# Attention with styled weights: where VectorE's demodulation quarter and GpSimd's scaled values stand

### What does this kernel compute?

```python
x = x * s1[:, None, :]                       # the "styled x"
x = (x - mu) * rsqrt(var + EPS_IN)
q_dc, k_dc, v_dc = [rsqrt(einsum('oi,bi->bo', w**2, s1**2) + EPS_DM) for w in (q_w, k_w, v_w)]
w_dc, u_dc       = [rsqrt(einsum('oi,bi->bo', w**2, s2**2) + EPS_DM) for w in (w_w, u_w)]
q, k = (x @ q_w.T) * q_dc, (x @ k_w.T) * k_dc
v = (x @ v_w.T) * v_dc * s2                  # the "scaled values", also the skip
out = softmax(q k^T * scale) v               # per head
x = x_in + (out @ w_w.T) * w_dc + (v @ u_w.T) * u_dc
```

### What was edited?

VectorE's list: in groups 2 to 5 of layer 0 the demodulation piece moves from ahead of the next group's maximum to behind it. GpSimd's list: the scaled values wait, besides what they waited for, until VectorE has written the styled x of the body in which they run; the first scaling and the last two have no such wait.

```diff
-            def skip_values(n, l, g):
+            def skip_values(n, l, g, styled):
                 pl.wait_ge(v_r, n * 2 + 2)
                 pl.wait_ge(tab_r, l * 2 + 2)
+                if styled:
+                    pl.wait_ge(xs_r, n + 3)
                 pl.tensor_tensor(vsc[...], vTd[...], vs_t[...], ALU.mult).then_inc(vs_r, 1)
 
-            def body(it, g, after):
+            def body(it, g, after, last=False):
...
                 if after:
-                    skip_values(it + 1, *after)
+                    skip_values(it + 1, *after, not last)
 
-            skip_values(0, 0, 0)
+            skip_values(0, 0, 0, False)
...
-                    body(l * G + g, g, (n // G, n % G) if n < AT else None)
+                    body(l * G + g, g, (n // G, n % G) if n < AT else None, n + 2 >= AT)
...
                 out_of(it, l, g, 0)
+                if one:
+                    largest(it + 1, 0)
                 if l == 0 and g in (2, 3, 4, 5):
                     demodulation_piece(1, g - 2)
-                if one:
-                    largest(it + 1, 0)
                 out_of(it, l, g, 1)
```

### Where does the old version spend its time?

How to read it: one execution, slowest core, us unless ns; L and a number is a source line. 1 busy time by engine, 2 the same in 40 slices (tenths; PEclk the granted TensorE clock), 3 DMA queues, 4 the chain that set the end, 5 groups by cost and what they waited for, 6 DMA issues and landing times. The chain is left out here.

```text
span 1780.7 us, 43798 instructions
## 1 busy us (share of the span) xinstructions
PE 1680.3 (94%) x14852; PEld 750.7 (42%) x14852; DVE 1609.2 (90%) x2492; ACT 1306.8 (73%) x2213; POOL 685.2 (38%) x702
## 2 busy tenths in 40 slices
PE   7999999999999999789999999999998899999998
PEld 3555555555554555332222224445553322222244
DVE  5899999899877999989999997679999999999975
ACT  5655566565646999889999992079998899999910
POOL 0233233323332223557676550012235576756400
PEclk9999999999999999899999999999998999999999
DMA  4000000000002444544545667524446445456678
GB/s 163 2 1 0 1 1 32 2 1 0 1 1 87 172 152 165 192 146 138 183 149 190 226 187 236 190 87 172 174 145 204 141 150 178 145 195 195 188 232 272
DMA packets 126456, 226.85 MB, mean 127 GB/s; under 512 B 35620, under 2 KB 61220, under 8 KB 117540
## 3 DMA queue, kind: packets, MB, share of 16 engines
q1 hardware_dynamic: 125912, 223.51, 38.1%
q10 hardware_dynamic: 432, 1.84, 0.3%
HBM read 141.95 MB, written 83.36 MB: 127 GB/s over the span
## 5 line engine op out<-in xcount | busy, mean ns | idle before, releaser
L1062 ACT ACTIVATE R<-q,Ast 128x512 f32<-128x512 f32 x1016 | 632.9, 709 | 34.4 <-DVE q L2084 32.1
L2084 DVE SCALAR_TENSOR_TENSOR q<-R,PS 128x512 f32<-128x512 f32 x1008 | 610.6, 680 | 9.4 <-ACT R L1062 6.4
L627 POOL TENSOR_TENSOR Uw<-Ub,rowmask 96x512 bf16<-96x512 bf16 x256 | 335.5, 1345 | 144.0 <-PE PS L1509 131.8
L1509 PE MATMUL PS<-xq,Uw 97*128 97x512 bf16 x1024 | 326.6, 391 | 46.8 <-DVE q L2084 37.4
L1526 PE MATMUL PS<-q,Wy 128*32 128x512 f32 x2016 | 280.1, 611 | 0.4 <-DVE q L2084 0.4
L1509 PEld LDWEIGHTS PS<-xq,Uw 97*128 97x128 bf16 x1024 | 84.6, 97 | 363.5 <-DVE q L2084 271.1
L1177 PE MATMUL PS<-X,Win 128*128 (+1 forms) x456 | 213.6, 606 | 0.1
L1078 PE MATMUL PS<-xn,Wl 128*128 128x512 f32 x384 | 188.0, 614 | 0.7 <-DVE xn L1648 0.7
L548 POOL TENSOR_TENSOR ex<-ex,rs 128x1024 f32<-128x1024 f32 x32 | 77.5, 2423 | 203.2 <-DVE rs L1671 203.2
L1766 DVE SCALAR_TENSOR_TENSOR acc<-xp,Wc,acc 128x512 f32<-128x512 f32 x192 | 134.6, 749 | 2.6 <-DVE eC L1888 0.2
L1177 PEld LDWEIGHTS PS<-X,Win 128*128 128x128 f32 x456 | 82.6, 191 | 92.1 <-issue 91.3
(11 more groups left out here) (183 smaller groups left out, 2630.9 us busy)
## 6 DMA issues: line engine op xcount, KB each, us to landing
xq<-xpart_d SPq DMA_DIRECT2D x384, 192.0 KB
sg_d<-sg SPq DMA_DIRECT2D x16, 1024.0 KB, 5.2
xn_d<-z SPq DMA_DIRECT2D x16, 1024.0 KB, 3.9
y_d<-ys SPq DMA_DIRECT2D x64, 256.0 KB, 3.9
xnp<-xn_d SPq DMA_DIRECT2D x16, 1024.0 KB, 8.2
sgp<-sg_d SPq DMA_DIRECT2D x16, 1024.0 KB, 11.7
xpart_d<-xh SPq DMA_DIRECT2D x16, 512.0 KB, 2.9
xpart_d<-xmi SPq DMA_DIRECT2D x16, 512.0 KB, 3.7
```

Of the source, the lines that this page charges most:

```text
L627: pl.tensor_tensor(Uw[0:XROWS, h, w, :, :, :], Ub[0:XROWS, w, 0:N, ds(s0, CH)].rearrange("p n t -> p t n").unsqueeze(2).broadcast_to([XROW ...
L1062: act.activation((end if end and (h, t) == (1, CH - 1) else R)[:, w, :], q[:, t % 2, w, :], ACT.Relu, scale=Ast[:, h, w, t:t + 1], bias=CL ...
L1509: pe.matmul(PS[:, w, :], Uw[0:KROWS, h, w, t, :, :].rearrange("p b n -> p (b n)"), xq[0:KROWS, hb, w, s8 % XT, :], start=True, stop=True). ...
L2084: v.scalar_tensor_tensor(out=q[:, s8 % 2, w, :], in0=R[:, w, :], scalar=2 * CLIP, in1=PS[:, w, :], op0=ALU.min, op1=ALU.subtract).then_inc ...
```

### What were the times without the change?

| | us |
|---|---|
| median of 3 runs | 1785.19 (1783.34 to 1785.89) |
| profiled execution, its time | 1782.5 |
| span of the profile | 1780.7 |
| first to last scaling of the values | 36.9 to 504.4 |
| VectorE busy over the span | 1609.2 (90%) |
| TensorE busy over the span | 1680.3 (94%) |
| GpSimd busy over the span | 685.2 (38%) |
| VectorE from 95 to 470, idle before L1658 (maximum, 24 of them), for TensorE's scores | 12.1 |
| the same, before L1668 (sum, 24 of them), for ScalarE's exponential | 2.0 |

### Faster or slower?

New time over old: 0.9963, so close to no change.

The changed kernel took 1779.0 us as a median of 5 runs (1776.78 to 1779.33), against 1785.19 us (1783.34 to 1786.42, 5 runs) before: ratio 0.9963, 95% interval 0.9948 to 0.9977. Its profiled execution took 1779.33 us with a span of 1777.5 us, 3.2 us less than the span before. The other numbers are from the two traces.

What follows compares the result with a forecast made beforehand. In attention groups with a quarter, TensorE and VectorE wait for each other in turn, so VectorE's lateness is passed on. Four groups at 1.0 us give 4.0 us off 1785.19: 1781.2 us, range 1779.6 to 1784.2.

Steps and rivals of the forecast that it cites:

- The collisions: Attention groups with a quarter: GpSimd's t delays the quarter, its scaled values delay styled x; together they make up 1.7 us.
- What the place of the quarter is worth: Quarter behind the maximum: rest delayed 0.75 us, 0.25 less than now; alone, styled x at 134.4 still meets the scaled values.
- 1.0 of 1.35 us for each group: VectorE's sum waits for the exponential, so each of four quarter groups gains 1.0 of 1.35 us, 4.0 us in all.
- The plain groups: Attention groups without a quarter: the wait moves the scaled values' end by about 0.3 us; their reader comes long after.
- The way to a slower kernel: The 0.3 us in some 13 groups reach TensorE through GpSimd's next product, costing 4 us and more: about 1786 us; slower 0.05.
- from 4.0 us in the attention part to the time of the whole: Whole kernel: four groups' 4.0 us gives 1781.2 us, range 1779.6 to 1784.2; chance 0.58 faster by over 0.2%.

### Why was the prediction right in its mechanism and its time was off?

**The main cause.** In the four groups of attention that hold a quarter of the demodulation, VectorE's styled x (a product of two tensors in on-chip memory, 128x1024) began while GpSimd wrote its scaled values: at 134.65 us, beside a product of GpSimd from 133.99 to 135.90. It took 2.32 us in place of 1.22, and of these 1.1 us about 0.8 reached the next group. The new wait makes GpSimd begin second and lets it find VectorE done. With this wait alone a group with one of the first three quarters fell from 32.10 to 31.32 us and the attention part, from GpSimd's product at 108 us to its last one, became 3.3 us shorter; with both edits it became 4.1 us shorter, in two separate executions (4.11 and 4.12). These 4.1 us are the part of the measured 6.2 that the change is shown to cause.

**The collisions.** The prediction read two of them from the ends of instructions: the quarter ended 0.7 us behind GpSimd's sum of residual and skip, and the styled x 1.1 us behind GpSimd's scaled values, each by about the time it needs when alone. This was right: free of GpSimd the quarter took 0.81 us (estimate 0.8; before 2.71) and the styled x 1.22. The section "Who interferes with whom" of the Trainium skill's page "SBUF — State Buffer" says that a VectorE instruction with two inputs in SBUF contends with a GpSimd instruction that reads SBUF, that the one that issues second is blocked fully, and that a reduction never is. The traces agree in both directions: GpSimd's scaled values took 2.68 us when the styled x had begun 0.3 us ahead of them, 1.90 when it was over, and VectorE's sum, a reduction, took 2.29 us right beside them and 2.28 where GpSimd was idle.

**What the place of the quarter is worth.** The prediction said that the move of the quarter behind the maximum would alone gain 0.25 us up to the styled x and lose it there again. With the quarter moved and no wait the attention part kept its length (0.01 us), although VectorE's idle time ahead of the maximum came back (1.58 us) and the quarter's instruction lost 1.9 us. The styled x took 2.55 us, since GpSimd's product ended when it always did. Only with the wait does the move bring its 0.8 us, over all four groups.

**1.0 of 1.35 us for each group.** The two edits together take 0.25 and 1.1 us out of VectorE's list, and the prediction counted 1.0 us of them for each of the four groups, because the sum over the exponentials then waits for ScalarE. This was right for the first three: such a group fell from 32.10 to 31.10 us, and the sum, without idle time before, now waits 0.24 us for the exponential. The fourth, with its two small operations, fell by 1.10 us (32.00 to 30.90), which makes 4.1 in place of 4.0. With the three products of 128x640 left out altogether such a group took 30.38 us, the plain length, so a quarter behind the maximum still costs 0.7 us; the idle time lies ahead of the maximum and does not pay for it.

**The plain groups.** The prediction let the wait move the end of GpSimd's scaled values by 0.3 us at no cost. Its idle time before the next product fell from 1.84 to 1.50 us, and the plain group stayed at 30.38 and 30.39 us. The way to a slower kernel, that this delay reaches TensorE, did not come about.

**The step that failed: from 4.0 us in the attention part to the time of the whole, with a range of 1779.6 to 1784.2.** The median came out 6.2 us lower, at 1779.0. The prediction carried the attention part's gain into the median as if the other 1260 us stood still, gave their scatter no term, and left 1.6 us below its middle. They do not stand still: in six profiled executions, all with the same work behind attention, apart from values, it took 1259.5 to 1262.5 us. And the profiled execution before had taken 1782.5 us, 2.7 below the median, which should have widened the range.

The traces show one place where such a difference arises. Four matrix products of TensorE on the scaled values, at the end of attention, in two executions of the same changed kernel:

```profile
510.94 3.78 PE L1080 MATMUL PS<-vsc,Wl 128*128 128x512 f32 x4 [1.91 <-DVE ex L1664]
```

```profile
511.58 1.99 PE L1080 MATMUL PS<-vsc,Wl 128*128 128x512 f32 x4 [1.91 <-DVE ex L1664]
```

TensorE had idled 1.91 us ahead of them both times. In the first execution the granted clock was then 0.50, the lower of its two levels, from 512 to 516 us; in the second it stayed at 1.00. These products and the two batches behind them took 7.78 us in the first and 4.85 in the second. A small write of VectorE near the start of the next part (`eC`) came 20.35 us behind GpSimd's last product in the first and 17.43 in the second: 2.9 us between two executions of one kernel, of which later places give a part back (1261.9 and 1260.2 us in all). The attention part up to GpSimd's last product took 407.83 and 407.82 us.

In the second set of runs, 12 against 35, the same kernel was 3.8 us faster by the medians (ratio 0.9981, interval 0.9969 to 0.9993), and the interval holds the predicted 0.9978. The 35 runs of the unchanged kernel alone lie between 1776.14 and 1788.09 us. By an estimate from these runs, with five drawn from the 12 and five from the 35, the median of the changed kernel lies 6.2 us or more below the other in about one case of six. The first interval, 0.9948 to 0.9977, ends just at 4.1 us. So 4.1 us are shown and belong to the change; the further 2 us of the first measurement did not repeat and are most likely scatter between executions. This last is argued and not shown, for the two executions of that measurement that have traces differ by only 3.2 us.

### What carries over to other kernels?

Where VectorE and GpSimd each have a product of two tensors in on-chip memory, look at which begins first and at the ends: here the second, when it was blocked, ended about one clean duration behind the first. A wait on the engine that has slack, so that it goes second, was worth more here (3.3 of 4.1 us) than the move on the busy engine; and moving an instruction out of one collision brought nothing while the next one behind it was fixed by the other engine's end. A predicted gain of some us in a kernel of 1800 needs a range as wide as its runs scatter: 35 runs of this one spread over 12 us.

### What did the runs show of the hardware that was not expected?

What a blocked instruction lost here was set by the other engine's end, whatever its own size. GpSimd's sum of residual and skip ran from 222.88 to 225.24 us. The small product of the last quarter, 128x128, began at 223.31 beside it and took 2.07 us, up to 225.38; behind the maximum, with GpSimd idle, it took 0.28 us, a seventh. In all three blocked shapes the end lay 0.13 to 0.15 us less than the clean duration behind GpSimd's end: 0.14 us for this product (0.28 alone), 0.68 for the quarter (0.81 alone), 1.07 for the styled x (1.22 alone). The line of VectorE before, from 95 to 470 us (count, then busy time in us and mean in ns, then the idle time before):

```profile
L1737 DVE SCALAR_TENSOR_TENSOR qk_t<-dco 128x128 f32<-128x128 f32 x1 | 2.1, 2073 | 0.0
```

and after:

```profile
L1739 DVE SCALAR_TENSOR_TENSOR qk_t<-dco 128x128 f32<-128x128 f32 x1 | 0.3, 281 | 0.0
```

Each blocked product of VectorE shows as a long one, with no idle time and no releaser; its duration against that of the same shape elsewhere gives it away.
